# Two diagonals of 32x32 TensorE tiles, tokens stored by parity, and a TensorE product for the softmax denominators

## The diff under test

Tokens are stored in another order: the 8 chunks of 128 tokens that share their upper three bits are placed by `CODE`, those with an even number of set bits in the first half (bank 0), the others in the second. A block whose upper bits aren't 111 (112 of 128) then meets as many queries in one half as in the other, at the same places. Its product is written as two halves, one into each PSUM bank of the unit: bank 0 with tiles (g, g), bank 1 with tiles (g, g+1), g from 0 to 3. The values are loaded twice, once for each diagonal. The denominators are a product of each unit's exponentials with a 128x32 selector, into four 32-row groups of one PSUM bank, copied out once by ACT; the sums on POOL and DVE go. DVE's row maximum alternates between two accumulators, one in PSUM and one in SBUF, which POOL clears, and is masked at the end in two halves. Loads of the next iteration, the projections, the second variance and the subset sums are moved; SP loads the residual that ACT copied. Cut to its core:

```diff
+CODE = (2, 6, 5, 1, 4, 0, 3, 7)
+def place_of(j):
+    return CODE[j // LOWS] * LOWS + j % LOWS
+def paired(j):
+    return j // LOWS != TOPS - 1
+def half_cols(j):
+    return block_cols(j) // 2 if paired(j) else block_cols(j)
+def chunks_seen(j, bank):
+    return sorted(CODE[t] - 4 * bank for t in range(TOPS) if not t & (j // LOWS) and CODE[t] // 4 == bank)
+def half_pieces(j, bank):
+    seen = chunks_seen(j, bank)
+    if not seen:
+        return []
+    dims = merged(chunk_dims(seen) + low_dims(j))
+    if len(dims) <= 3:
+        return [(0, count(dims), seen[0] * CHUNK, dims)]
+    low = merged(low_dims(j))
+    n = count(low)
+    return [(q * n, n, c * CHUNK, low) for q, c in enumerate(seen)]
...
 # TensorE: scores
-                        for top in ((0, 1) if nj > HALF else (None,)):
-                            for off, n, rs in pieces(j, nj, fixed_top=top):
-                                for p in DIAGONAL:
-                                    last = mm(view_block(dst[p, c:c + n], rs), diag[p, KEYS_AT[jh], p, jr],
-                                              view_queries(k_t[p, :], rs),
-                                              start=True, stop=True)
+                        for runs in zip(*(half_pieces(j, bank) for bank in range(1 + paired(j)))):
+                            for bank, (off, n, first, dims) in enumerate(runs):
+                                for g in range(4):
+                                    last = mm(flat_like(dst[QUAD[(g + bank) % 4]], bank * HALF + col + off, dims),
+                                              kd[QUAD[g], :, place_of(j)],
+                                              bank_queries(qry[QUAD[g], :], bank, first, dims), start=True, stop=True)
...
 # TensorE: values, and now the denominators of the unit behind them
-                        for top in (0, 1):
-                            for off, n, rs in pieces(j, nj, fixed_top=top):
-                                for p in DIAGONAL:
-                                    last = mm(view_queries(acc[p, :], rs), diag[p, VALS_AT[jh], p, jr],
-                                              view_block(score[p, col + off:col + off + n], rs),
+                        for runs in zip(*(half_pieces(j, bank) for bank in range(1 + paired(j)))):
+                            for bank, (off, n, first, dims) in enumerate(runs):
+                                for g in range(4):
+                                    rows = QUAD[(g + bank) % 4]
+                                    last = mm(bank_queries(acc[QUAD[g], :], bank, first, dims),
+                                              vd[rows, bank, :, place_of(j)],
+                                              flat_like(score[rows], u * UNIT + bank * HALF + col + off, dims),
...
+                    for j, col in ORDER[u]:
+                        for bank in range(1 + paired(j)):
+                            t = 2 * bank + fed[bank] % 2
+                            fed[bank] += 1
+                            for off, n, first, dims in half_pieces(j, bank):
+                                last = mm(view(DEN[QUAD[t]], first, dims), sel_den,
+                                          flat_like(score[:], u * UNIT + bank * HALF + col + off, dims),
+                                          start=False, stop=(j == LAST_FED[t]), skip_group_check=True)
+                    if with_tail and u == VAR_AFTER:
+                        pe.wait_ge(s_e0, it + 1)
+                        tail(it - 1, "var2")
...
 # VectorE: maximum
-                    side = "q_t" if high > 0 and high % 2 else "red"
-                    r = view_queries(q_t[:] if side == "q_t" else red[:], rs)
+                    side = k % 2
+                    r = view((mb if side else red[:]), first, dims)
...
 # VectorE and GpSimd: the sums that go
-                for k, (u, col, off, n, rs) in enumerate(HIGHP):
...
-                        V.tensor_tensor(r, r, s, ALU.add).then_inc(s_dend, 1)
...
-                for k, (u, col, off, n, rs) in enumerate(LOWP):
...
-                        P.tensor_tensor(r, r, s, ALU.add).then_inc(s_den, 1)
...
 # SP: loads of keys (whole) and values (once for each diagonal)
+                for h in range(HEADS):
+                    p = slice(h * HD, (h + 1) * HD)
+                    sp.dma_start(kd[p, h % 4 * LO:(h % 4 + 1) * LO, :],
+                                 keys[p].rearrange("p (l j) -> p l j", l=LO)).then_inc(s_kx, 16)
+                sp.wait_ge(s_pv, ONE + it)
+                sp.wait_ge(s_vst, it * 16 + 16)
+                for bank in range(2):
+                    for h in range(HEADS):
+                        to = (h * LO + bank * TILE) % 128
+                        sp.dma_start(vd[to:to + LO, bank, h % 4 * HD:(h % 4 + 1) * HD, :],
+                                     v_dram[h * HD:(h + 1) * HD, :].rearrange("d (l j) -> l d j", l=LO))\
+                            .then_inc(s_vx, 16)
+                sp.dma_start(vz, v_dram).then_inc(s_vz, 16)
```

More of the change, by code:

```diff
@@ L36 @@
 TILE = 32
-DIAGONAL = [slice(a, a + TILE) for a in range(0, 128, TILE)]
+QUAD = [slice(a, a + TILE) for a in range(0, 128, TILE)]
+TOPS, LOWS = 8, 16
+CHUNK = LOWS * LO
+CODE = (2, 6, 5, 1, 4, 0, 3, 7)
+assert all((bin(t).count("1") & 1) == CODE[t] // 4 for t in range(TOPS))
+def place_of(j):
+    return CODE[j // LOWS] * LOWS + j % LOWS
 def block_cols(j):
     return LO << (BITS - bin(j).count("1"))
-def packing(js):
-    total = sum(block_cols(j) for j in js)
-    first = max(block_cols(js[0]) // HALF, 1)
-    room = [HALF] * (total // HALF) + [total % HALF]
[L53 to L57, removed]
+def paired(j):
+    return j // LOWS != TOPS - 1
@@ new lines, in half_cols, with merged @@
+def half_cols(j):
+    return block_cols(j) // 2 if paired(j) else block_cols(j)
+def merged(dims):
+    out = []
+    for stride, count in dims:
+        if count == 1:
+            continue
+        if out and out[-1][0] == stride * count:
+            out[-1] = [stride, out[-1][1] * count]
+        else:
+            out.append([stride, count])
+    return out
+def chunks_seen(j, bank):
+    return sorted(CODE[t] - 4 * bank for t in range(TOPS) if not t & (j // LOWS) and CODE[t] // 4 == bank)
@@ new lines, in low_dims, with arithmetic, chunk_dims, count @@
+def low_dims(j):
+    return [[LO << k, 2] for k in (3, 2, 1, 0) if not j >> k & 1] + [[1, LO]]
+def arithmetic(v):
+    return len({b - a for a, b in zip(v, v[1:])}) <= 1
+def chunk_dims(v):
+    return [[(v[1] - v[0]) * CHUNK, len(v)]] if len(v) > 1 else []
+def count(dims):
+    n = 1
+    for _, c in dims:
+        n *= c
+    return n
+def half_pieces(j, bank):
[8 more added lines that the diff above has]
+    return [(q * n, n, c * CHUNK, low) for q, c in enumerate(seen)]
@@ new lines, in block_pieces @@
+def block_pieces(j, col):
+    if paired(j):
+        a, b = chunks_seen(j, 0), [c + 4 for c in chunks_seen(j, 1)]
+        outer = chunk_dims(a + b) if arithmetic(a + b) else [[(b[0] - a[0]) * CHUNK, 2]] + chunk_dims(a)
+        dims = merged(outer + low_dims(j))
+        if len(dims) <= 3:
+            return [(col, merged([[HALF, 2], [1, half_cols(j)]]), a[0] * CHUNK, dims)]
+    return [(col + bank * HALF + off, [[1, n]], bank * HALF + first, dims)
+            for bank in range(2) for off, n, first, dims in half_pieces(j, bank)]
@@ new lines, in view, with flat_like, packing @@
+def view(ap, first, dims):
+    return bass.AP(ap.tensor, ap.offset + first, [list(ap.ap[0])] + [list(d) for d in dims])
+def flat_like(ap, first, dims):
+    out, stride = [], 1
+    for _, c in reversed(dims):
+        out.insert(0, [stride, c])
+        stride *= c
+    return view(ap, first, out)
+def packing():
+    pairs = sorted((j for j in range(1, BLOCKS) if paired(j)), key=lambda j: (-half_cols(j), j))
+    alone = sorted((j for j in range(BLOCKS) if not paired(j)), key=lambda j: (-half_cols(j), j))
+    total = sum(half_cols(j) for j in pairs)
+    room = [HALF] * (total // HALF) + [total % HALF]
+    bins = [[] for _ in room]
+    for j in pairs:
@@ L92, in pieces @@
[L92 to L141, removed]
@@ L144, in view_queries @@
[L144 to L159, removed]
@@ L164, in product_order @@
-def product_order(u):
-    blocks = sorted((p for p in PLACE if u * UNIT <= p[1] < (u + 1) * UNIT), key=lambda p: (p[0] >= BLOCKS // 2, -p[2]))
+    left = HALF - total % HALF
+    for j in list(alone):
+        if half_cols(j) <= left and half_cols(j) != TILE:
+            bins[-1].append(j)
+            left -= half_cols(j)
+            alone.remove(j)
+    assert left == 0
+    out = []
+    full = sorted(bins[:-1], key=len)
+    mixed = []
+    while full:
+        mixed.append(full.pop())
+        if full:
+            mixed.append(full.pop(0))
@@ new lines, in packing @@
+    for js in [[0]] + mixed + [bins[-1], alone]:
+        col, unit = 0, []
+        for j in js:
+            unit.append((j, col))
+            col += half_cols(j)
+        assert col <= HALF
```

(161 more changed lines are left out.)

369 lines of the change are left out of this document (143 added, 226 removed).

## The computation

```python
smask = (i[:, None] & i[None, :]) == 0
def layer(h, p):
    q, k, v = heads(h @ wq + bq_), heads(h @ wk + bk_), heads(h @ wv + bv_)
    scores = jnp.einsum('bhqd,bhkd->bhqk', q, k) * scale * smask
    a = jax.nn.softmax(scores, axis=-1)
    att = merge(jnp.einsum('bhqk,bhkd->bhqd', a, v)) @ wo + bo_
    h = _ln(h + att, g1, be1)
    ff = jax.nn.gelu(h @ w1 + b1_, approximate=False) @ w2 + b2_
    return _ln(h + ff, g2, be2)
```

## The kernel as it stood

| | |
|---|---|
| median of 3 executions (lowest, highest) | 3632.51 us (3629.33, 3637.05) |
| the profiled execution, its time | 3630.26 us |
| its span in the profile | 3628.4 us |
| mean granted TensorE clock | 0.919 |
| busy: PE, PEld, DVE, ACT, POOL | 84%, 55%, 72%, 46%, 37% |
| chain that ended last: PE, DVE, issue, ACT | 63%, 16%, 11%, 9% |

### One profiled run, no edit

The page is one execution under the profiler, slowest core; times in us unless marked ns, Lnnn a source line. Parts: engine busy times, 40 slices in busy tenths (PEclk is TensorE's granted clock), DMA queues, the critical chain, the costliest instruction groups (busy, mean ns, idle before and its releaser), DMA issues.

```text
span 3628.4 us, 161866 instructions
## 1 busy us (share of the span) xinstructions
PE 3057.8 (84%) x67516; PEld 2011.5 (55%) x67516; DVE 2606.6 (72%) x9159; ACT 1679.1 (46%) x1969; POOL 1335.2 (37%) x2047
## 2 busy tenths in 40 slices
PE   4798888889889888888888888888988988975699
PEld 1656655655555565565565665565565566553233
DVE  3877777786786787786787777778678778754544
ACT  3445454454454464554454545445445445435222
POOL 3424434533533532542542443353353354230000
PEclk8899999998999999999899999999889999987899
DMA  2101101110100100110110110110010010020000
GB/s 78 27 18 39 29 18 38 37 30 18 39 28 19 40 27 19 38 30 17 38 29 17 39 35 13 36 38 29 18 39 28 19 40 29 18 77 12 3 9 12
DMA packets 91118, 105.93 MB, mean 29 GB/s; under 512 B 64880, under 2 KB 68208, under 8 KB 90400
## 3 DMA queue, kind: packets, MB, share of 16 engines
q1 hardware_dynamic: 86944, 82.95, 8.2%
q10 hardware_dynamic: 3456, 12.58, 0.9%
HBM read 53.53 MB, written 29.36 MB: 23 GB/s over the span
## 4 chain that ended last, share of the span: by engine, by line
PE 63%; DVE 16%; issue 11%; ACT 9%; DMA 1%; SPq 0%; DVEq 0%; ACTq 0%
PE acc L648 23%; PE ring L606 15%; PE acc L557 5%; DVE red L1026 5%; PE ring L574 4%; ACT score L847 3%; PE acc L563 3%; DVE score L1075 2%; PE acc L738 2%; PE ring L727 2%; PE ring L728 2%; DVE q_t L1026 1%; PE red L668 1%; DVE res L928 1%; PE ring L622 1%
## 5 line engine op out<-in xcount | busy, mean ns | idle before, releaser
L648 PE MATMUL acc<-score,diag 32*32 32x128 f32 (+6 forms) x37440 | 939.4, 254 | 199.3 <-issue 167.9
L648 PEld LDWEIGHTS acc<-score,diag 32*32 32x32 f32 x37440 | 817.0, 137 | 348.3 <-issue 313.6
L606 PE MATMUL ring<-k_t,diag 32*32 32x64 f32 (+5 forms) x26688 | 900.1, 288 | 117.4 <-ACT score L847 63.6
L1026 DVE TENSOR_TENSOR red<-red,score 128x32 f32<-128x32 f32 (+5 forms) x2520 | 759.8, 301 | 265.1 <-ACT score L847 204.1
L1264 POOL TENSOR_TENSOR q_t<-q_t,score 128x64 f32<-128x64 f32 (+4 forms) x1728 | 860.5, 498 | 135.5 <-POOL q_t L1264 0.2
L606 PEld LDWEIGHTS ring<-k_t,diag 32*32 32x32 f32 x26688 | 630.1, 136 | 452.3 <-issue 391.5
L847 ACT ACTIVATE score<-ring 128x1024 f32<-128x1024 f32 (+3 forms) x456 | 419.7, 937 | 564.3 <-PE ring L606 564.3
L1075 DVE TENSOR_TENSOR score<-red,score 128x64 f32<-128x64 f32 (+6 forms) x3312 | 655.0, 273 | 0.8
L865 ACT ACTIVATE score<-score 128x1024 f32<-128x1024 f32 (+3 forms) x456 | 420.1, 967 | 93.2 <-DVE score L1075 92.6
L1239 POOL TENSOR_TENSOR n_t<-n_t 128x512 f32<-128x512 f32 x240 | 293.9, 1224 | 455.9 <-DMA v_scratch<-n_t 438.9
L1093 DVE TENSOR_TENSOR red<-red,score 128x64 f32<-128x64 f32 (+5 forms) x1536 | 387.3, 252 | 57.0 <-ACT score L865 1.8
(11 more groups left out here) (186 smaller groups left out, 2674.8 us busy)
## 6 DMA issues: line engine op xcount, KB each, us to landing
wb_s<-in_wb SPq DMA_DIRECT2D x24, 581.0 KB, 5.6
h_in<-h_scratch SPq DMA_DIRECT2D x24, 512.0 KB, 5.5
diag<-gl SPq DMA_DIRECT2D x768, 16.0 KB
v_scratch<-n_t SPq DMA_DIRECT2D x24, 512.0 KB, 4.4
diag<-v_scratch SPq DMA_DIRECT2D x768, 16.0 KB
h_scratch<-att ACTq DMA_DIRECT2D x24, 512.0 KB, 6.2
wa_s<-in_wa SPq DMA_DIRECT2D x24, 193.5 KB, 5.8
score<-in_x_t SPq DMA_DIRECT2D x8, 512.0 KB, 6.1
```

The lines of the kernel that those rows point to most:

```text
L606: last = mm(view_block(dst[p, c:c + n], rs), diag[p, KEYS_AT[jh], p, jr], view_queries(k_t[p, :], rs), start=True, stop=True)
L648: last = mm(view_queries(acc[p, :], rs), diag[p, VALS_AT[jh], p, jr], view_block(score[p, col + off:col + off + n], rs), start=(j == 0), s ...
L1026: V.tensor_tensor(r, r, s, ALU.max).then_inc(s_max, 1)
```

## Expected

TensorE was taken to bound the score and value stages; savings of 11 and 13 us, plus 2 or 3 for sums and maxima, less 10 for denominators, gave 16 to 18 us an iteration: 3,200 us, range 2,950 to 3,660.

## Measured

The kernel now needs 19.6% more time.

The changed kernel takes 4342.64 us (4333.02 to 4358.76, 4 runs) against 3630.92 us; the ratio is 1.196, with a 95% interval of 1.192 to 1.201. That is 712 us more, or 29.7 us for each of the 24 iterations. The profiled execution took 4358.76 us, with a span of 4356.8 us and a mean granted clock of 0.870 (0.919 before).

A forecast was written before the change was run, and what follows sets the result against it.

The forecast's parts named there:

- the price of a record, 6.25 ns: Score and value products: each matmul record costs 6.25 ns beside its columns, fitted from rows of score units.
- the columns fall to half: Score and value products: two diagonals at once cut column time from 28.7 to 14.4 us in each product.
- The 25 to 27 us for each product: TensorE time an iteration forecast for the score product and for the value product, from 36 and 39 us.
- The 10 us for the denominators on TensorE: New denominator product: costs TensorE about 10 us an iteration, a quarter of a unit's columns and some 500 records.
- The 2 or 3 us for taking the sums off VectorE and GpSimd: Denominator sums, mostly run beside TensorE: removing them saves only 2 or 3 us an iteration.
- the two alternating maxima: Row maximum on VectorE: alternating between two accumulators is worth only 2 or 3 us an iteration.
- 16 to 18 us an iteration: Whole kernel: net saving forecast for each iteration, about 430 us in all.
- two tiles on the same rows taking turns: Score and value products: columns stay at 28.7 us, 16 us an iteration are lost, about 4,020 us in all.

## Looking back

### Why the prediction was wrong

The cause of the slowdown is the number of TensorE instructions. In one iteration the changed kernel has 1,936 matmul records in the score product, 1,936 in the value product and 484 in the denominator product, where the kernel before had 1,112 and 1,560 (a record is one matmul instruction in the trace, and each has a weight load of its own). In the value stage TensorE is held by the delivery of its instructions, and the stage takes 32 to 34 ns a record in every kernel that was run (all matmuls of the stage, the projections for the next iteration among them):

| kernel | value stage, us | matmul records in it | ns a record |
|---|---|---|---|
| before | 53.27 | 1,573 | 33.9 |
| changed | 80.26 | 2,437 | 32.9 |
| before, value product in more pieces | 81.28 | 2,508 | 32.4 |
| changed, 8 columns for every matmul | 77.85 | 2,436 | 32.0 |
| changed, both halves on one diagonal | 83.37 | 2,437 | 34.2 |
| changed, denominator product cut to two units | 66.09 | 1,979 | 33.4 |

The quotient alone would not show a delivery: in the first row TensorE is busy for 87% of the stage, and with both halves on one diagonal for 89%. The packets of the instruction queue do. By their starts in the traces they are 3.3 to 3.5 us apart at the closest in each of these six stages, and in the kernel before 8 of the 11 distances lie between 3.36 and 4.08 us. Nor does the stage follow the array's time: with 8 columns for every matmul TensorE was busy for 13.3 us less, and the stage was 2.4 us shorter.

The decisive run left the change out: cutting the value product of the kernel before into more pieces of the same columns, 936 records more an iteration, took it from 3640 to 4303 us, 29.5 ns a record. That is nearly as slow as the changed kernel with its 4343 us. The wait can be seen in the timelines: 127 or 128 records, 256 instructions with their weight loads, run in 1.7 to 3 us; then TensorE stands still until 3.5 to 4 us have passed since the group began, while the instruction queue brings one packet of 16 KB for each group (19 packets in the value stage of the changed kernel, whose 2,437 records are 19.0 groups of 128). The Trainium skill, "Runtime: NRT & Kernel Launch", section "Instruction fetch mechanics", says that instructions are refilled in blocks of 16 KiB, 256 instructions, the next one fetched while the current one runs. The trace agrees with the size of the block: 885 packets hold 14.50 MB. In the same section the Trainium skill calls the cost of crossing a block mostly hidden; here it was not, with 605 us of "issue" ahead of the three products (idle time for which the profile shows no other engine or transfer to wait for), and the measurement decides.

Point by point:

- The step that failed is the price of a record, 6.25 ns. It was the slope between two stretches of the score stage, 80 records in 2.18 us and 136 in 2.53 us. That is what a record costs over a stretch of about one packet with long feed-forward matmuls ahead of it, during which the next packet can arrive: in the changed kernel 254 records, two packets, ran without a stall at both places of an iteration where a projection of 3.92 us stood among them. Kept up over a stage, a record costs 32 to 34 ns, and the kernel before already paid this in its value stage: 53.27 us for 1,573 records, with 168 us of "issue" ahead of the value product in all. The prediction summed columns and records as if the array were all that TensorE has, and so priced the 376 further records of the value product at 2.4 us and the 484 of the denominators, with their columns, at 10 us, less than the 14.4 us that it took off for the columns. At 29.5 to 33 ns, 860 records are 25 to 28 us, and the value stage grew by 27.0.
- The projections stood in the sum at nothing. Two of the three now read their tokens with a step of eight floats, and four records take 3.92 us where the third takes 1.98. With both halves on one diagonal they took 3.91 us too, at a granted clock of 1.00, so this is not the clock. It is 3.5 us more busy time in each value stage; how much of it adds to the stage was not tried, since instructions arrive meanwhile.
- That the columns fall to half was right as a mechanism. The block of 512 columns in each half takes 1.98 us on two diagonals and 3.64 us when both halves are put on one, at about half of the full clock in both (0.53 and 0.50). But the gain was mostly not on the path: with both halves on one diagonal the kernel took 4454 us, so that the second diagonal is worth about 111 us here, 4.6 us an iteration, not the 29 us by which the columns were to shrink.
- The 25 to 27 us for each product came out as 33.9 us (score) and 34.9 us (value) of busy time, plus 10.9 and 13.8 us of idle time ahead of them.
- The 10 us for the denominators on TensorE came out near by luck: the kernel without nearly all of that product took 4080 us, 10.9 us an iteration less. But its busy time of 19.6 us was twice the estimate, the value stage shrank by 14.2 us, 31 ns for each record taken out, and the score stage grew by 4.0.
- The 2 or 3 us for taking the sums off VectorE and GpSimd did not show. (The prediction names the two alternating maxima as worth as much again; its 16 to 18 us an iteration holds one such term, and with both the sum is 18 to 20.) VectorE stands idle for 49.8 us at the end of the value stage, and GpSimd fell from 37% to 11% busy, while TensorE finishes later than before.
- The score stage had room: before, it took 56 ns a record (65.43 us for 1,164), and 824 records more, with half of the columns gone, cost 4.6 us there. At 69.99 us for 1,989 records, 35 ns each, it is now near the price of the value stage. A likely reason for the room is that the feed-forward and layer-norm matmuls between the units, about 0.5 us each, need few instructions for their time; this was not tested.
- The way by which the prediction saw itself fail, two tiles on the same rows taking turns, at about 4,020 us, gave the right direction for a wrong reason. That they run side by side is shown by the 1.98 us above.

### What to carry to other kernels

Count the instructions of a stage beside its columns. Where TensorE shows "issue" waits after regular numbers of records, divide the stage by its records before any change that cuts work into smaller pieces: if the quotient is already at that of the delivery (here some 30 ns for a matmul with its weight load) and the instruction queue's packets come at even, smallest distances, more pieces cost their full price, and faster pieces gain little. Take the price of an instruction from a whole stage, not from a short stretch behind long matmuls.

### What was not expected of the hardware

- Instructions reach TensorE in packets of 16 KB, and in the value stages of these kernels no faster than one every 3.3 to 3.5 us, also with almost no other DMA traffic (three in 14 us, beside 0.02 MB). Groups of 128 records that run in 1.7 to 2.6 us then leave the array idle for 1.1 to 1.8 us each. In the four groups shown from the changed kernel a packet begins to move 1.1 to 1.3 us after a group has started, and the next group starts 2.6 to 2.8 us after that; so the next packet seems to be sent for only when the current one runs.
- The granted clock was lower where TensorE was busy for less: in the value stage 0.57 (busy 64%) with 8 columns for each matmul, 0.86 (79%) in the changed kernel, 0.93 (89%) with both halves on one diagonal; in the score stage 0.70, 0.85 and 0.95. The matmuls that were not touched pay for it: the 512-column matmuls of one feed-forward group in the score stage took 842, 700 and 623 ns in these three.
- Matmuls on two diagonals of 32x32 tiles, two tiles to each group of 32 rows, stream side by side at nearly full effect (1.98 us against 3.64 for one diagonal). Most of the gain was lost to the time between two packets: TensorE's busy time is 16.1 us shorter with two diagonals in the two stages together, and the stages 3.5 us. Why a packet takes 3.3 us or more to come, when three of them keep 16 engines busy for 1.8% of 14 us, some 1.3 us of one engine each, was not tried.
